# The three middle pairs of layer norms, taken in two halves of two token tiles

## The diff under test

Tiles 0 and 1 are the first half, tiles 2 and 3 the second. In norms 1 to 6 each step of VectorE, the roots, the turned rows' copies and the low parts are issued once for each half. The second norm of a pair has its own moments (`mv2`, `rstd2`). The outputs and turned rows of the two halves go to two PSUM banks where both are in use at once. The product of `means` moves behind the normalised tiles, and the subtraction of the means (`take_means`) behind the low part. The fillers are fewer.

```diff
+TURNED, TURNED_LATE = (0, 7), (7, 4)
+Y_BANKS = {1: (1, 2), 3: (5, 6), 5: (7, 7)}
...
 # GpSimd
-            inverse_root(5)
-            inverse_root(6)
+            for n in (5, 6):
+                for half in range(2):
+                    inverse_root_half(n, half)
...
 # ScalarE
+            def copy_xnT_half(n, half):
+                act.wait_ge(xnT_ps, 2 * n + half)
+                act.copy(xh[:, 0, tokens_of(half)], bank(TURNED[half])[:, tokens_of(half)]).then_inc(xnT_ready, 1)
             def root(n):
-                act.wait_ge(var_ready, n + 1)
-                act.activation(ve[:, :], mv[:, :, 1], ACT.Sqrt, bias=eps_ln[:, 0:1]).then_inc(root_act, 1)
+                m = moments(n)[0]
+                for half in range(2):
+                    act.wait_ge(var_ready, var_of(n, half))
+                    act.activation(ve[:, columns_of(half)], m[:, columns_of(half), 1], ACT.Sqrt,
+                                   bias=eps_ln[:, 0:1]).then_inc(root_act, 1)
...
-            act.wait_ge(xmT_ps, 1)
-            act.copy(xmT, bank(7))
-            act.copy(xh[:, 0, :], bank(7)).then_inc(xh_hi, 1)
+            for half in range(2):
+                a = tokens_of(half)
+                act.wait_ge(xmT_ps, half + 1)
+                act.copy(xmT[:, a], bank(TURNED_LATE[half])[:, a])
+                act.copy(xh[:, 0, a], bank(TURNED_LATE[half])[:, a]).then_inc(xh_hi, 1)
...
 # TensorE
-            def keep_clock_through(norm):
-                for n, k in ((norm, 8), (norm + 1, 4)):
-                    keep_clock_up(k, 6, ident_b, masks_b[:, 0:512])
-                    pe.wait_ge(var_ready, n + 1)
-                keep_clock_up(3, 6, ident_b, masks_b[:, 0:512])
+            def keep_clock_through(norm, first, then, late):
+                keep_clock_up(first, 3, ident_b, masks_b[:, 0:512])
+                pe.wait_ge(var_ready, var_of(norm, 1))
+                keep_clock_up(then, 3, ident_b, masks_b[:, 0:512])
+                pe.wait_ge(var_ready, var_of(norm + 1, 0))
+                keep_clock_up(late, 3, ident_b, masks_b[:, 0:512])
-            keep_clock_through(1)
+            keep_clock_through(1, 3, 3, 2)
             turn_rows(1)
-            keep_clock_up(3, 6, ident_b, masks_b[:, 0:512])
+            keep_clock_up(2, 3, ident_b, masks_b[:, 0:512])
             for part, ready, n in ((0, xnT_ready, 2), (1, xl_ready, 1)):
-                pe.wait_ge(ready, n)
-                for f in range(FC):
-                    last = mm(bank(1 + f), ternary_b[:, 0, f * P:(f + 1) * P], xh[:, part, :], ...)
+                for half in range(2):
+                    a = tokens_of(half)
+                    pe.wait_ge(ready, n + half)
+                    for f in range(FC):
+                        last = mm(bank(1 + f)[:, a], ternary_b[:, 0, f * P:(f + 1) * P], xh[:, part, a], ...)
...
-            keep_clock_through(3)
+            keep_clock_through(3, 6, 6, 3)
...
-            keep_clock_up(32, 5, ident_b, masks_b[:, 0:512])
+            keep_clock_up(23, 5, ident_b, masks_b[:, 0:512])
             pe.wait_ge(split, CHUNKS)
             for t in range(T):
                 pe.wait_ge(em_ready, t + 1)
-                last = pe.transpose(ps[:, 7, t * P:(t + 1) * P], em[:, t, :], ident_f)
-            last.then_inc(xmT_ps, 1)
-            keep_clock_up(5, 5, ident_b, masks_b[:, 0:512])
-            pe.wait_ge(xh_hi, 1)
+                last = pe.transpose(ps[:, TURNED_LATE[t // 2], t * P:(t + 1) * P], em[:, t, :], ident_f)
+                if t % 2:
+                    last.then_inc(xmT_ps, 1)
+            keep_clock_up(2, 5, ident_b, masks_b[:, 0:512])
             for t in range(T):
+                if t % 2 == 0:
+                    pe.wait_ge(xh_hi, t // 2 + 1)
                 last = mm(ps[:, 6, t * NE:(t + 1) * NE], xmT[:, t * P:(t + 1) * P], c["gate_w"][:, :])
...
 # VectorE (the pair replaces add_block and norm_rows)
+            def norm_pair(n, dst, ready):
+                for half in range(2):
+                    dve.wait_ge(y_ps, n + half)
+                    spread(n, rows_of(Y_BANKS[n][half]), half)
+                for half in range(2):
+                    inverse(n, half)
+                    for t in tiles_of(half):
+                        last = dve.scalar_tensor_tensor(out=x[:, t, :], in0=rows_of(Y_BANKS[n][half])[:, t, :],
+                                                        scalar=rstd[:, t:t + 1], in1=x[:, t, :], op0=ALU.mult,
+                                                        op1=ALU.add)
+                    step(last)
+                    spread(n + 1, x, half)
+                for half in range(2):
+                    inverse(n + 1, half)
+                    if n == 5 and half == 0:
+                        dve.wait_ge(split, CHUNKS)
+                    for t in tiles_of(half):
+                        normalise(dst, x, t, mv2, rstd2).then_inc(ready, 1)
                 step(dve.tensor_tensor(means[:, :], mv[:, :, 0], rstd[:, :], ALU.mult))
...
-            add_block(1, 0)
-            norm_rows(xn, x, xn_ready)
+            norm_pair(1, xn, xn_ready)
+            low_xnT(1)
             take_means(xn_ready, 2 * T)
-            low_xnT(1)
...
-            add_block(7, 2)
-            dve.wait_ge(split, CHUNKS)
-            norm_rows(em, x, em_ready)
+            norm_pair(5, em, em_ready)
+            for half in range(2):
+                a = tokens_of(half)
+                dve.wait_ge(xh_hi, half + 1)
+                dve.tensor_tensor(xh[:, 1, a], xmT[:, a], xh[:, 0, a], ALU.subtract).then_inc(xh_lo, 1)
             take_means(em_ready, T)
-            dve.wait_ge(xh_hi, 1)
-            dve.tensor_tensor(xh[:, 1, :], xmT, xh[:, 0, :], ALU.subtract).then_inc(xh_lo, 1)
```

More of the change, by code:

```diff
@@ L134, in build @@
         rstd = sb("rstd", [P, T])
+        mv2 = sb("mv2", [P, T, 2])
+        rstd2 = sb("rstd2", [P, T])
         means = sb("means", [P, T])
@@ L229, in rows_of, with var_of, moments, tiles_of @@
             return bank(i).rearrange("p (t d) -> p t d", t=T)
+        def var_of(n, half=1):
+            return 1 if n == 0 else 14 if n == 7 else 2 * n + half
+        def moments(n):
+            return (mv, rstd) if n % 2 else (mv2, rstd2)
+        def tiles_of(half):
+            return range(2 * half, 2 * half + 2)
+        def columns_of(half):
+            return slice(2 * half, 2 * half + 2)
+        def tokens_of(half):
+            return slice(2 * half * P, 2 * half * P + 2 * P)
         x_loaded = sem("x_loaded")
@@ L378, in inverse_root, with inverse_root_half @@
             def inverse_root(n):
-                pool.wait_ge(var_ready, n + 1)
+                pool.wait_ge(var_ready, var_of(n))
                 pool.tensor_tensor(rstd[:, :], ve[:, :], mhalf[:, 0:T], ALU.pow).then_inc(root_pool, 1)
+            def inverse_root_half(n, half):
+                r, a = moments(n)[1], columns_of(half)
+                pool.wait_ge(var_ready, var_of(n, half))
+                pool.tensor_tensor(r[:, a], ve[:, a], mhalf[:, a], ALU.pow).then_inc(root_pool, 1)
             steps = [0]
@@ L624, in _ @@
             root(2)
-            copy_xnT(1, xh[:, 0, :])
+            for half in range(2):
+                copy_xnT_half(1, half)
             for f in range(FC):
@@ L635, in _ @@
             act.preload_act_table_set("natural_log_exp_and_others")
-            copy_xnT(2, xh[:, 0, :])
+            for half in range(2):
+                copy_xnT_half(2, half)
             def copy_tile(p, a):
@@ L775, in turn_rows @@
                     pe.wait_ge(xn_ready, T * n + t + 1)
-                    last = pe.transpose(ps[:, 0, t * P:(t + 1) * P], xn[:, t, :], ident_f)
-                last.then_inc(xnT_ps, 1)
+                    last = pe.transpose(ps[:, TURNED[t // 2] if n else 0, t * P:(t + 1) * P], xn[:, t, :], ident_f)
+                    if n and t % 2:
+                        last.then_inc(xnT_ps, 1)
+                if n == 0:
+                    last.then_inc(xnT_ps, 1)
             def bias_rows(bk, w):
-                mm(rows_of(bk), onesf[0:1, :], w[0:1, :].unsqueeze(1).to_broadcast([1, T, D]), stop=False)
+                for half in range(2):
+                    mm(rows_of(bk[half])[:, tiles_of(half)[0]:tiles_of(half)[0] + 2], onesf[0:1, :],
+                       w[0:1, :].unsqueeze(1).to_broadcast([1, 2, D]), stop=False)
             pe.wait_ge(warm_set, 1)
@@ L1001, in _ @@
-            keep_clock_through(1)
+                last = mm(ps[:, Y_BANKS[1][t // 2], t * P:(t + 1) * P], mixT[:, t * P:(t + 1) * P], c["out_w"][:, :],
+                          start=False)
+                if t % 2:
+                    last.then_inc(y_ps, 1)
+            def keep_clock_through(norm, first, then, late):
[4 more added lines that the diff above has]
+                keep_clock_up(late, 3, ident_b, masks_b[:, 0:512])
@@ L1002, in _ @@
+            bias_rows(Y_BANKS[3], c["b2"])
+            keep_clock_through(1, 3, 3, 2)
             turn_rows(1)
```

(96 more changed lines are left out.)

23 lines of the change are left out of this document (8 added, 15 removed).

## The computation

```python
x = x + _layernorm(local_and_latent_attention(_layernorm(x)))   # 16 heads of 8, window 128, gate
x = x + _layernorm(ternary_ffn(_layernorm(x)))                  # 128 -> 512 -> 128, relu
x = x + _layernorm(rope_attention(_layernorm(x)))               # 16 heads of 64, causal
x = x + _layernorm(moe(_layernorm(x)))                          # 8 experts, top 2, gelu
```

## Where the time went without the edit

| | before |
|---|---|
| time, median of 2 runs | 290.66 us (290.38 to 290.94) |
| the profiled execution's own time | 290.68 us |
| its span, slowest core (all cores) | 288.5 us (286.2 to 288.5) |
| mean granted TensorE clock, by core | 0.970 to 0.981 of full speed |
| TensorE matmul busy | 254.6 us (88%) |
| VectorE busy | 198.2 us (69%) |
| ScalarE busy | 168.2 us (58%) |
| GpSimd busy | 172.5 us (60%) |
| first pair, first statistics to last normalised tile | 78.17 to 84.26 |
| second pair, the same | 93.15 to 99.23 |
| third pair, the same | 204.14 to 211.78 |

### Profiler output for the unedited kernel

How to read it: one execution, slowest core, us unless ns; L and a number is a source line. 1 busy time by engine, 2 the same in 40 slices (tenths; PEclk the granted TensorE clock), 3 DMA queues, 4 the chain that set the end, 5 groups by cost and what they waited for, 6 DMA issues and landing times.

```text
span 288.5 us, 7493 instructions; the slowest of 8 cores (286.2 to 288.5 us)
## 1 busy us (share of the span) xinstructions
PE 254.6 (88%) x3017; PEld 185.1 (64%) x3021; DVE 198.2 (69%) x479; ACT 168.2 (58%) x331; POOL 172.5 (60%) x159
## 2 busy tenths in 40 slices
PE   7699998999798764879999998999999899999970
PEld 3345655665435253557787777778668799999960
DVE  3756376537467867798999999766648755555544
ACT  1376946445213375699899886862036566666630
POOL 1535849960000079899989889998114656556551
PEclk9999979999879999899999999999999999999997
DMA  6893560499700000000000004781000000000001
GB/s 151 242 162 100 125 207 7 73 149 156 137 2 0 0 5 0 2 0 2 3 2 2 3 2 116 218 262 70 2 0 2 0 3 2 0 2 3 0 2 36
DMA packets 7618, 16.25 MB, mean 56 GB/s; under 512 B 2048, under 2 KB 4256, under 8 KB 7328
## 3 DMA queue, kind: packets, MB, share of 16 engines
q1 hardware_dynamic: 6576, 11.21, 13.2%
q0 software_dynamic: 576, 4.19, 9.4%
q10 hardware_dynamic: 432, 0.37, 0.8%
HBM read 19.71 MB, written 0.26 MB: 69 GB/s over the span
## 4 chain that ended last, share of the span: by engine, by line
PE 56%; DVE 22%; ACT 8%; POOL 6%; issue 5%; DMA 1%; POOLq 1%; DVEq 0%; ACTq 0%
PE ps L765 50%; DVE mxw L1584 5%; DVE ve L1565 2%; DVE bst L1312 2%; PE ps L1182 1%; DMA x<-in_x 1%; POOL region L507 1%; PE ps L1071 1%; POOL rstd L381 1%; POOL gu_b L482 1%; POOL gu_b L487 1%; PE ps L1147 1%; DVE gu_b L1557 1%; DVE region L1539 1%; PE ps L776 1%
## 5 line engine op out<-in xcount | busy, mean ns | idle before, releaser
L507 POOL TENSOR_TENSOR region<-stage,region 128x512 bf16<-128x512 f32 x32 | 37.0, 1162 | 32.0 <-ACT region L750 31.9
L765 PE MATMUL ps<-region 128*128 128x256 bf16 (+7 forms) x428 | 53.6, 290 | 1.4 <-DVE region L1539 0.9
L765 PE MATMUL ps<-xh,gu_b 128*128 128x256 bf16 x384 | 46.6, 273 | 0.0
L765 PE MATMUL ps<-masks_b,ident_b 128*128 128x512 bf16 (+2 forms) x164 | 42.5, 368 | 2.8 <-DVE mv L1315 1.9
L1698 DVE TENSOR_TENSOR stage<-region,ps 128x256 f32<-128x256 f32 x64 | 26.2, 419 | 24.9 <-ACT region L756 24.8
L765 PEld LDWEIGHTS ps<-xh,gu_b 128*128 128x128 bf16 x384 | 36.4, 98 | 3.7
L765 PEld LDWEIGHTS ps<-region 64*128 64x128 bf16 (+3 forms) x428 | 25.9, 98 | 14.0 <-issue 2.9
L756 ACT ACTIVATE region<-ps 128x256 f32<-128x256 f32 x64 | 23.8, 383 | 18.0 <-PE ps L765 17.9
L765 PEld LDWEIGHTS ps<-masks_b,ident_b 128*128 128x128 bf16 x167 | 16.0, 103 | 23.3 <-issue 8.3
L1390 DVE TENSOR_REDUCE mxb<-ps 128x2 bf16<-128x512 f32 (+1 forms) x28 | 18.3, 687 | 15.9 <-PE ps L765 15.7
L765 PE MATMUL ps<-down_b,region 128*128 128x128 bf16 x384 | 26.5, 219 | 2.0 <-POOL region L507 2.0
(11 more groups left out here) (214 smaller groups left out, 497.7 us busy)
## 6 DMA issues: line engine op xcount, KB each, us to landing
stage<-in_gu SPq DMA_DIRECT2D x6, 512.0 KB, 5.1
gu_b<-in_gu POOLq DMA_DIRECT2D x1, 2048.0 KB, 18.8
stage<-in_down SPq DMA_DIRECT2D x3, 512.0 KB, 4.2
stage<-in_wqkv SPq DMA_DIRECT2D x2, 512.0 KB, 7.3
down_b<-in_down POOLq DMA_DIRECT2D x1, 1024.0 KB, 17.0
first_w<-in_gu SPq DMA_DIRECT2D x2, 512.0 KB, 4.3
wqkv_b<-in_wqkv POOLq DMA_DIRECT2D x1, 768.0 KB, 11.2
region<-in_masks SPq DMA_DIRECT2D x1, 512.0 KB, 6.0
```

The lines of the kernel that those rows point to most:

```text
L507: pool.tensor_tensor(h1[:, n % 4, 1, :], h1f[:, n % 4, :], h1[:, n % 4, 0, :], ALU.subtract)\
L765: return pe.matmul(o, l, r, start=start, stop=stop, skip_group_check=True)
```

## Timing with the edit

New time over old: 0.9895, so faster.

| | before | after |
|---|---|---|
| time, median | 290.6 us (10 runs) | 287.23 us (11 runs) |
| ratio after to before, 95% interval | | 0.9895 (0.9869 to 0.992) |
| span by core | 286.2 to 288.5 | 282.7 to 285.3 |
| mean granted TensorE clock by core | 0.970 to 0.981 | 0.968 to 0.986 |

The kernel is 1.05% faster, about 3.1 us by the ratio. The page after, for its slowest core (now core 2, before it was core 4): span, busy shares, the granted clock in 40 slices and the chain that ended last.

The account below looks back on a forecast made before the run. The end of each of the three middle pairs was taken as set by a serial chain, with TensorE itself last in the first pair. Gains of 1.3, 0.9 to 1.0 and 1.4 us made 3.7, from 290.66 to 286.9 us, range 285.0 to 289.3.

Parts of the forecast that it names:

- First pair: First pair of norms: eight fillers end earlier and the first half's statistics start sooner; 1.3 us gained.
- here TensorE itself is last: First pair: fifteen fillers take 5.05 us and end 0.85 us after the last normalised tile.
- Second pair: Second pair of norms: hidden root waits plus copy and low part run half by half; 0.9 to 1.0 us gained.
- The norms' part: Second pair: two 0.37 us root waits hide, smaller VectorE instructions take most back; about 0.3 us stays.
- The overlap of the copies: Second pair: copy (0.58) and low part (0.69) run behind the transposes, half of each remaining; 0.6 us gained.
- Third pair: Third pair of norms: root waits and copies gain, the means cost some back; sum 1.4 us gained.
- The roots: Third pair: of two 1.16 us GpSimd waits, one is mostly covered and the other partly; about 1.0 us gained.
- Copies and low parts: Third pair: copies (0.59) and low part (0.69) leave only halves at the end; 0.9 us gained.
- The means: Third pair: their subtraction stands ahead of the router's maxima, which the first gelu awaits; costs 0.5 us.
- The stages behind each pair are otherwise unchanged: Vector, scalar and expert stages behind each pair start earlier by the pairs' gains, and are otherwise unchanged.
- The way in which it could have gone wrong: Expert stage: fewer fillers let TensorE's clock fall to half speed, 7 us costing 3.5 us; time 291.5 us.

## Review

### Why the prediction was right, and where it was not

Predicted were 286.9 us (285.0 to 289.3) and a change within 2%; measured were 287.23 us. The pairs gave 3.3 us of the 3.7 us forecast. The total came closer than its terms: the first and second pair were priced too high and the third too low.

**The cause.** The kernel is faster because the serial chain in the three pairs is shorter, 0.9, 0.7 and 1.7 us in the mean of the cores. Two parts of the change make that, and they need each other: with the halves alone, under the old filler counts, the kernel took 288.73 us beside 290.47, 1.7 us less; with the new filler counts alone it took 293.13 us beside 290.47, 2.2 us more by the ratio; both together give 3.1 us by the ratio. Fewer fillers free TensorE earlier, which is worth 0.85 us in the third pair (10.56 us from its first statistics to the first gelu, 11.41 with the old counts), but only where the halves keep TensorE's idle gaps short. Without the halves TensorE stood idle for 2.09 and 0.73 us in that pair, its granted clock fell to 0.50 as the expert stage began, and that stage took 74.24 us for 72.10.

**First pair, 1.3 us predicted, 0.9 measured.** The step that failed was "here TensorE itself is last". It was read from the slowest core, one of two in eight whose fillers ran at the lower clock and held the transposes; there the stretch from the mixed rows' copy to the first relu took 11.94 us, on the other six 10.35. On five of those six the last fillers end just before the first normalised tile (core 3, with a short stretch of lower clock, loses nothing either). Core 0 before:

```profile
81.76 0.82 PE L765 MATMUL ps<-masks_b,ident_b 128*128 128x512 bf16 x3 [0.74 <-DVE mv L1315]
82.28 1.12 DVE L1332 TENSOR_SCALAR norm<-x,mv,rstd 128x128 f32<-128x128 f32 x4
...
82.69 1.10 PE L776 MATMUL ps<-c_ident_f,norm 128*128 128x128 f32 x4
```

The gain of the undisturbed cores is 10.35 to 9.49 us. It comes from the earlier start on the first half (0.45 us), from the norms (6.09 to 5.83 us from first statistics to last normalised tile) and from halved copies and low parts (1.80 to 1.24 us from there to the last low part). Some 0.4 us goes back because TensorE now has twelve half products ahead of the first relu's last one, so that the relu starts 1.03 us after the last low part and not 0.63. That last part is read from the traces and wasn't tried by itself. Nor do eight fillers always end in time: on the two cores of the changed kernel that had the lower clock through all of them they end 0.9 and 1.3 us after the first tile is normalised, and the stretch is 10.3 us. The mean depends on how many cores meet the lower clock there: three of the eight cores are above 10 us in the changed kernel's profile. With nothing but the subtraction of the means in the third pair moved further back, which leaves this pair's code alone, it was five of eight and 10.23 us in the mean. The 0.34 us a filler that the prediction took for the lower clock was a mean over both levels: the fillers start 0.43 us apart at the lower one, and 32 of them take 7.07 us, 0.22 each, at the full one.

**Second pair, 0.9 to 1.0 predicted, 0.7 measured.** The norms' part was right: the waits of 0.37 us went, smaller instructions ate most of it, 6.08 to 5.83 us. The overlap of the copies was over-sized, 0.6 us forecast: from the last normalised tile to the last low part it is 1.48 us for 1.80. ScalarE's table load, 1.28 us, ends at 97.46, and the first half's copy, whose rows were normalised by 96.52, starts at 97.48. This is read from the trace and wasn't tried by itself. The Trainium skill's page ScalarE: Activation LUTs, section What ACT_TABLE_LOAD costs, gives about 1283 ns for the load, and the trace agrees with 1.28 us; it adds 1380 ns for a drain, but here the copy starts 0.02 us after the load, so on this stream the measurement shows none.

**Third pair, 1.4 predicted, 1.7 measured.** The roots gave 1.24 us (7.64 to 6.40 us from first statistics to last normalised tile) for 1.0 predicted. One size was not foreseen: the power on GpSimd takes 0.73 us for 2 columns against 1.05 for 4, so the second half's root is nearly hidden too, 0.33 us of waiting being left of 2.29. With one root for all four tiles and the old filler counts the same stretch took 8.54 us: the halves without hidden roots are 0.9 us slower than no halves. Copies and low parts gave 0.76 us for 0.9 predicted. The means, priced at 0.5 us against the change, cost 0.3 to 0.4: from the last low part to the first gelu it is 0.3 us more than before, and moving the means behind the router's maxima brought the first gelu forward from 10.56 to 10.17 us.

**"The stages behind each pair are otherwise unchanged"** held for the two that the profiles can judge, 5.55 to 5.51 us between the first and second pair and 72.10 to 72.23 us in the expert stage. For the second attention, none of whose own code was touched, it is open. In the mean of the cores it took 102.66 us before and 103.07 in the changed kernel's profile, but 102.61 with only the subtraction of the means in the third pair moved further back, 102.53 with the halves and the old filler counts, and 102.61 with the new counts alone. What the three kernels with all steps in halves share is a wider spread over the cores, about 102.0 to 103.5 or 103.8, for 102.1 to 102.9 before and 102.4 to 102.8 with the new counts alone. The wider spread goes with where the lower clock falls. TensorE fills almost all of this stage once it runs steadily, 9.9 of each 10 us. Windows of 10 us of core 4 of the changed kernel, attention 102.0:

```profile
120.00:130.00 10.00, 8.19 (x138) 5.67 (x137) 9.27 (x15) 9.70 (x21) 9.69 (x11) 1.00 0.01 2
130.00:140.00 10.00, 9.93 (x186) 7.79 (x182) 9.81 (x18) 9.16 (x20) 9.33 (x11) 1.00 0.01 2
```

and of its core 2, attention 103.6:

```profile
120.00:130.00 10.00, 8.19 (x118) 5.67 (x118) 8.46 (x13) 9.15 (x19) 9.69 (x11) 0.86 0.01 2
130.00:140.00 10.00, 9.99 (x176) 7.63 (x174) 9.24 (x18) 8.39 (x18) 7.80 (x9) 0.96 0.01 2
```

The lower clock falls at 127 to 131 us on core 2, and VectorE and ScalarE do less in these windows. Cores 0, 2, 3 and 5, which have such a stretch at 125 to 131 us, took 103.7, 103.6, 103.7 and 103.0 us. Cores 1 and 6, which have one at 115 to 119, took 103.2, and cores 4 and 7, which have neither, 102.0 and 102.2. Before the change every core had its lower clock between 110 and 118 us, where TensorE was busy only about 7 of 10 us. What puts the stretch early or late on a core stays open. The 0.6 us that the stretch ahead of the first pair gave by the same profiles isn't the change's: with the new filler counts alone, and its own code that of before, it took 74.89 us, as in the changed kernel (74.86).

**The way in which it could have gone wrong** was named rightly and given to the wrong condition: that the fewer fillers let the clock fall as the expert stage begins. That is what the new counts do without the halves (2.1 us on that stage; 3.5 had been put on it) and what they do with the turned rows copied, and their low part formed, for all four tiles at once (2.3 us). With the whole change none of the eight cores showed it in the profiled run; with only the means moved, two of eight did. The Trainium skill's page TensorE: Matmul & The Clock Gate, section What's actually happening, says that "the default state is throttled, and activity releases the throttle"; by that rule the traces agree in the main: the lower clock is seen there on seven or eight cores where TensorE had idled most in the third pair (2.98 us with the roots whole, 2.09 and 0.73 us with the new counts alone, 0.44, 0.34 and 0.82 us with the turned rows whole), and on none where it had not idled (before, and with the halves and the old counts). The two cores with only the means moved fell after the same 0.44 and 0.34 us after which all cores of the changed kernel stayed up.

### What to carry to other kernels

Taking a serial chain in halves costs instructions (0.8 to 0.9 us for a pair of norms here) and pays only for waits on other engines that the other half can stand behind: price the waits first, 2.3 us for two GpSimd roots, 0.7 for two ScalarE roots. Filler matmuls have to be fitted again when the chain they stand beside changes length, in both directions: too many hold TensorE when its data is ready (0.85 us here), too few let its clock fall for the next stage (2.1 us here). Read a stretch on all cores before pricing it, for the page's slowest core can be the exception there.

### What the runs showed of the hardware

- A power of 128x2 fp32 on GpSimd took 0.69 to 0.73 us, one of 128x4 1.01 to 1.05 us: halving such a small operand saved a third of it. On VectorE two `bn_aggr` took 0.25 us and four 0.38.
- The same gaps need not give the same clock. In the changed kernel and in the one with only the means moved TensorE idled alike in the third pair (0.44 and 0.34 us on every core). In the second, two of eight cores fell to 0.50 as the expert stage began, and that stage took 73.7 and 73.8 us on them for 72.2 to 72.5 on the other six; in the changed kernel's own profile no core did.
- A stretch at the lower clock costs what TensorE has to do in it. On one core of the changed kernel the clock was at the lower level for about 3.3 us under fillers in the first pair, and the pair took 9.48 us, as on the cores without it; on another it fell as the pair's real products ran, and the pair took 11.09.
- A hidden root is worth more than its wait: the whole root on ScalarE left VectorE idle for 0.42 us, but lengthened each norm of the first pair by about 0.5 us (6.91 for 5.83 us over two), since the reciprocal had also run over the end of the statistics ahead of it.
